# Attention's weighted sums with the layer-normed rows as weights, in two column halves of TensorE

### Which function is being tuned?

```python
def _L0_attn_ref(inputs):              # inputs: the layer-normed rows, [8, 1024, 64]
    scores = jnp.einsum('bnd,bmd->bnm', inputs, inputs) / jnp.sqrt(d_k)
    weights = jax.nn.softmax(scores, axis=-1)
    context = jnp.einsum('bnm,bmd->bnd', weights, inputs)
    return context
...
h = _L0_tok_ref(x, ...)
h = h + _L0_attn_ref(_layernorm(h, axis=-1))
h = h + _L0_ffn_ref(_layernorm(h, axis=-1), ...)
h = h + _L1_attn_ref(_layernorm(h, axis=-1), ...)   # silu, 5-tap convolution, silu, scan, projection
h = h + _L1_ffn_ref(_layernorm(h, axis=-1), ...)
```

### What does the change do?

The weighted sums are turned round: the 128x64 layer-normed rows of a key tile are the weights, and 512 exponentials move. Even key tiles write partitions 0 to 63 of a bank, odd ones 64 to 127; the two query halves go to two banks. ScalarE copies the sums to SBUF, and eight f32 matmuls with the sums as weights and a "fold" matrix (two identities one above the other) moving turn them back and add the two halves. The sums of the softmax come from the exponentials' own accumulation: scores are symmetric in query and key, so a sum over the 1024 queries of a key row is that row's softmax sum. The ring has eight buffers; attention runs in batches of four steps. The turned rows of the group before now come after the eighth weighted sum and twelve scores, its input projection after all of attention; the division by the sums is one piece, behind the convolution; and the output projection's half that needs no scan is put ahead of it.

```diff
+        exps = [ering[:, k, :] for k in range(4)] + [
+            idx_all[:, k // 2, 2 * SEQ + k % 2 * SEQ:2 * SEQ + (k % 2 + 1) * SEQ].bitcast(F32) for k in range(4)]
+        rowsum = sb("rowsum", [P, 2, T])
+        fold = sb("fold", [P, D])
...
-        SSM_AT = 7
+        BATCH = 4
...
-            def exponentials(q, first, last, earlier=True):
-                for i in range(first, last):
+            def exponentials(q, batch, earlier=True):
+                for i in range(batch * BATCH, (batch + 1) * BATCH):
                     act.wait_ge(s_ready, q.count(SJ, i + 1))
-                    if i >= 4 or earlier:
-                        act.wait_ge(pv_done, q.count(SJ, i - 3))
-
-                    act.activation(ering[:, i % 4, :], wide[i % 4][:, :], ACT.Exp, scale=D ** -0.5).then_inc(exp_done, 1)
+                    if i >= 8 or earlier:
+                        act.wait_ge(pv_done, q.count(SJ, i - 7))
+                    act.activation(exps[i % 8], wide[i % 4][:, :], ACT.Exp, scale=D ** -0.5,
+                                   accum_out=rowsum[:, i // T, i % T:i % T + 1]).then_inc(exp_done, 1)
+
+            def context_sums(q, g):
+                s = parity(q)
+                if q.i is None and q.n == LAST:
+                    act.wait_ge(rows_ready, 1)
+                act.wait_ge(pv_done, q.count(SJ, (g + 1) * T))
+                act.activation(ctx_t[s][:, g * 512:(g + 1) * 512], outp[s if g == 0 else 1 - s][:, :],
+                               ACT.Copy).then_inc(ctx_summed, 1)
...
                 if front:
                     evacuate(q, 0)
-                    exponentials(q, 0, SSM_AT + 3, earlier=back)
+                    for batch in range(3):
+                        exponentials(q, batch, earlier=back)
+                    context_sums(q, 0)
                 if back:
                     evacuate(prev, 2)
                 if front:
-                    exponentials(q, SSM_AT + 3, SSM_AT + 4, earlier=back)
+                    exponentials(q, 3, earlier=back)
+                    context_sums(q, 1)
                 if back:
                     silu1(prev)
-                if front:
-                    exponentials(q, SSM_AT + 4, 2 * T, earlier=back)
...
             def weighted(q, i):
                 s = parity(q)
                 m, g = i % T, i // T
+                half = slice(m % 2 * D, (m % 2 + 1) * D)
                 pe.wait_ge(exp_done, q.count(SJ, i + 1))
-                if m == 0 and g == 1:
-                    pe.wait_ge(ctx_done, q.count(2, 1))
-                for n in range(4):
-                    last = pe.matmul(outp[s][:, n * W65:(n + 1) * W65], ering[:, i % 4, n * P:(n + 1) * P],
-                                     xn[s][:, m, :], start=(m == 0 and n == 0), stop=(m == T - 1),
-                                     skip_group_check=True)
-                last.then_inc(pv_done, 1)
-
-            def attention(q, earlier, beside):
-
-                lag = 2
-                for i in range(SJ + lag):
-                    if i < SJ:
-                        scores(q, i, earlier)
-                    if i >= lag:
-                        weighted(q, i - lag)
-                        beside(i - lag)
+                pe.matmul(outp[s if g == 0 else 1 - s][half, :], xn[s][:, m, 0:D], exps[i % 8],
+                          start=(m < 2), stop=(m >= T - 2)).then_inc(pv_done, 1)
+
+            def attention(q, earlier, back):
...
+                batch(score, 0)
+                batch(score, 1)
+                batch(weigh, 0)
+                batch(score, 2)
+                batch(weigh, 1)
+                if back:
+                    transposes(q.before(), 2)
+                batch(score, 3)
+                batch(weigh, 2)
+                batch(weigh, 3)
+                if back:
+                    ssm_in(q.before())
+                context_turned(q, back)
+
+            def context_turned(q, back):
+                s = parity(q)
+                pe.wait_ge(ctx_summed, q.count(2, 2))
+                if back:
+                    pe.wait_ge(silu1_done, q.count(2, 0))
+                for t in range(T):
+                    last = pe.matmul(trp[0][:, t * D:(t + 1) * D], ctx_t[s][:, t * P:(t + 1) * P], fold[:, :],
+                                     start=True, stop=True)
+                last.then_inc(ctx_ready, 1)
...
             def ssm_out(q):
 
                 s = parity(q)
+                pe.wait_ge(silu2_done, q + 1)
+                for t in range(T):
+                    pe.matmul(outp[s][:, t * D:(t + 1) * D], ysilu[s][:, t * P:(t + 1) * P], ssm_w2d[:, :],
+                              start=(t == 0), stop=False, skip_group_check=True)
                 pe.wait_ge(scan_done, q + 1)
                 for t in range(T):
-                    pe.matmul(outp[s][:, t * D:(t + 1) * D], gst[:, s, t * P:(t + 1) * P], ssm_w2bc[:, :],
-                              start=True, stop=False)
-                    last = pe.matmul(outp[s][:, t * D:(t + 1) * D], ysilu[s][:, t * P:(t + 1) * P], ssm_w2d[:, :],
-                                     start=False, stop=True)
+                    last = pe.matmul(outp[s][:, t * D:(t + 1) * D], gst[:, s, t * P:(t + 1) * P], ssm_w2bc[:, :],
+                                     start=False, stop=(t == T - 1), skip_group_check=True)
                 last.then_inc(mout_ready, 1)
...
-            def context(q, g):
-
-                s = parity(q)
-                dve.wait_ge(pv_done, q.count(SJ, (g + 1) * T))
-                o = outp[s][:, 0:4 * W65].rearrange("p (t d) -> p t d", d=W65)
-                step(dve.reciprocal(stat[:, 4, 0:4], o[:, :, D]))
-                step(dve.tensor_tensor(xc[:, 0:4, :], o[:, :, 0:D], bc(stat[:, 4, 0:4].unsqueeze(2), [P, 4, D]), ALU.mult))
-                dve.sem_inc(ctx_done, 1)
-                step(dve.tensor_tensor(h[s][:, 4 * g:4 * g + 4, :], h[s][:, 4 * g:4 * g + 4, :], xc[:, 0:4, :], ALU.add))
+            def context(q):
+
+                s = parity(q)
+                dve.wait_ge(ctx_ready, q + 1)
+                step(dve.tensor_tensor(stat[:, 4, :], rowsum[:, 0, :], rowsum[:, 1, :], ALU.add))
+                step(dve.reciprocal(stat[:, 4, :], stat[:, 4, :]))
+                step(dve.tensor_tensor(xc[:, :, :], trp[0][:, :].rearrange("p (t d) -> p t d", d=D),
+                                       bc(stat[:, 4, :].unsqueeze(2), SH), ALU.mult))
+                step(dve.tensor_tensor(h[s][:, :, :], h[s][:, :, :], xc[:, :, :], ALU.add))
...
                     split(2, 1 - s)
-                if front:
-                    context(q, 0)
                 if back and s == 0:
                     top_two(prev.before())
                 if back:
                     convolution(prev)
                 if front:
-                    context(q, 1)
+                    context(q)
                 if back:
                     scan(prev)
```

More of the change, by code:

```diff
@@ L162, in lm_tower @@
         moe_w1f = h_all[:, TH:, :].rearrange("p t d -> p (t d)")[:, 0:STAGE_E * HID2]
+        ctx_t = [ht[:, s, 0, :] for s in range(2)]
         yconv = [ht[:, s, 0, :] for s in range(2)]
@@ L219, in lm_tower @@
         LN = ("attention", "experts8", "ssm", "router")
-        hot_ready, ctx_done = sem("hot_ready"), sem("ctx_done")
+        hot_ready, ctx_summed, ctx_ready = sem("hot_ready"), sem("ctx_summed"), sem("ctx_ready")
         xn_ready = [sem(f"xn_ready_{name}") for name in LN]
@@ L409, in _ @@
             sp.wait_ge(hot_ready, SEQS)
+            sp.wait_ge(pv_done, SEQS * SJ)
             sp.dma_start(moe_b2.rearrange("p e d -> p (e d)"),
@@ L716, in weighted, with batch, score, weigh @@
                 m, g = i % T, i // T
+                half = slice(m % 2 * D, (m % 2 + 1) * D)
                 pe.wait_ge(exp_done, q.count(SJ, i + 1))
-                if m == 0 and g == 1:
-                    pe.wait_ge(ctx_done, q.count(2, 1))
-                for n in range(4):
-                    last = pe.matmul(outp[s][:, n * W65:(n + 1) * W65], ering[:, i % 4, n * P:(n + 1) * P],
-                                     xn[s][:, m, :], start=(m == 0 and n == 0), stop=(m == T - 1),
-                                     skip_group_check=True)
-                last.then_inc(pv_done, 1)
-            def attention(q, earlier, beside):
-                lag = 2
-                for i in range(SJ + lag):
-                    if i < SJ:
-                        scores(q, i, earlier)
-                    if i >= lag:
-                        weighted(q, i - lag)
-                        beside(i - lag)
+                pe.matmul(outp[s if g == 0 else 1 - s][half, :], xn[s][:, m, 0:D], exps[i % 8],
+                          start=(m < 2), stop=(m >= T - 2)).then_inc(pv_done, 1)
+            def attention(q, earlier, back):
+                def batch(f, b):
+                    for i in range(b * BATCH, (b + 1) * BATCH):
+                        f(i)
+                def score(i):
+                    scores(q, i, earlier)
```

(8 more changed lines are left out.)

### Where does the old version spend its time?

How to read it: one execution, slowest core, us unless ns; L and a number is a source line. 1 busy time by engine, 2 the same in 40 slices (tenths; PEclk the granted TensorE clock), 3 DMA queues, 4 the chain that set the end, 5 groups by cost and what they waited for, 6 DMA issues and landing times. The chain is left out here.

```text
span 1066.4 us, 16485 instructions
## 1 busy us (share of the span) xinstructions
PE 725.2 (68%) x4499; PEld 546.4 (51%) x4502; DVE 639.2 (60%) x1760; ACT 313.0 (29%) x600; POOL 311.6 (29%) x290
## 2 busy tenths in 40 slices
PE   0556478898969889788984588534399979993000
PEld 0443256476556565565762166221398969893000
DVE  4345988787867887687879777856721111115111
ACT  0222044263343352442630244112133323331000
POOL 0045550000000000000000057740277537733774
PEclk9977767997987889879978587855556565656555
DMA  2953400100001000000010000010133334432111
GB/s 55 377 103 69 68 3 1 21 2 21 1 0 20 0 0 20 1 0 0 0 79 0 1 17 24 26 34 0 26 106 106 108 83 105 109 99 79 36 34 38
DMA packets 80753, 49.93 MB, mean 47 GB/s; under 512 B 54592, under 2 KB 73408, under 8 KB 79552
## 3 DMA queue, kind: packets, MB, share of 16 engines
q1 hardware_dynamic: 72512, 40.99, 14.6%
q0 software_dynamic: 8192, 8.40, 2.9%
HBM read 17.87 MB, written 23.10 MB: 38 GB/s over the span
## 5 line engine op out<-in xcount | busy, mean ns | idle before, releaser
L499 POOL DMA_INDIRECT xs_dram<-xn_all,x_rows x128 | 128.4, 1003 | 568.2 <-DVEq L1228 529.8
L721 PEld LDWEIGHTS outp<-xn,ering 128*128 128x128 f32 x1024 | 141.7, 205 | 23.2 <-issue 5.0
L1274 DVE TENSOR_TENSOR ering<-outp,idx_all 128x64 f32<-128x64 f32 x256 | 40.3, 218 | 163.4 <-PE outp L894 163.0
L721 PE MATMUL outp<-xn,ering 128*128 128x65 f32 x1024 | 136.1, 282 | 1.1 <-ACT ering L548 0.6
L894 PE MATMUL outp<-moe_w,ht 128*128 x512 | 114.8, 401 | 16.3 <-DVEq L1264 8.3
L765 PE MATMUL wide<-ffn_wd,ht 128*128 128x512 f32 x256 | 122.2, 629 | 0.0
L894 PEld LDWEIGHTS outp<-moe_w,ht 128*128 128x128 f32 x512 | 106.5, 308 | 24.0 <-issue 23.9
L639 ACT ACTIVATE ht<-wide,moe_b 128x128 f32<-128x128 f32 x256 | 73.0, 368 | 150.0 <-PE wide L688 146.3
L688 PE MATMUL wide<-ering,moe_w 128*128 128x128 f16 x768 | 96.2, 300 | 10.9 <-DVEq L1221 5.1
L535 ACT ACTIVATE xt<-trp 128x512 f16<-128x512 f16 (+1 forms) x56 | 34.2, 656 | 230.0 <-PE trp L677 230.0
L677 PE MATMUL trp<-ident,xs 128*128 128x128 f16 x384 | 37.9, 264 | 93.3 <-DVEq L1021 58.4
(11 more groups left out here) (195 smaller groups left out, 1075.1 us busy)
## 6 DMA issues: line engine op xcount, KB each, us to landing
xs_dram<-xn_all SPq DMA_DIRECT2D x8, 1024.0 KB, 15.3
ys_dram<-ering SPq DMA_DIRECT2D x64, 128.0 KB
idx_all<-idx_dram SPq DMA_DIRECT2D x8, 512.0 KB, 5.2
h_all<-in_L_ffn_W SPq DMA_DIRECT2D x8, 512.0 KB, 7.1
idx_all<-in_L_ffn_b SPq DMA_DIRECT2D x1, 2048.0 KB, 7.0
xs_dram<-xn_all,x_rows POOLq DMA_INDIRECT x128, 2.1
out<-h_all SPq DMA_DIRECT2D x8, 256.0 KB, 2.6
ering<-xs_dram SPq DMA_TRANSPOSE x64
```

What stands on the lines that cost most here:

```text
L499: pool.indirect_dma_start(out=xs_dram[half][:, :], out_offset=bass.IndirectOffsetOnAxis(ap=x_rows[half][:, k, t:t + 1], axis=0), in_=xn_al ...
L721: last = pe.matmul(outp[s][:, n * W65:(n + 1) * W65], ering[:, i % 4, n * P:(n + 1) * P], xn[s][:, m, :], start=(m == 0 and n == 0), stop= ...
```

### What were the times without the change?

| | |
|---|---|
| time, median of 3 | 1067.11 us |
| the profiled execution's own time, and its span | 1068.32 us, 1066.4 us |
| busy: TensorE matmul, weight load | 725.2 us (68%), 546.4 us (51%) |
| busy: VectorE, ScalarE, GpSimd | 639.2 us (60%), 313.0 us (29%), 311.6 us (29%) |
| mean granted clock of TensorE | 0.729 of full speed |
| weighted sums (line 721), 1024 matmul records | 136.1 us |
| scores (lines 709 and 711), 256 records | 56.2 and 56.3 us |
| exponentials (line 548), 128 | 75.1 us |

### Did it help?

The edit cost 2.4% of the run time.

The kernel after the change takes 1092.36 us (median of 4 runs, 1090.45 to 1094.41) beside 1067.08 us before; the ratio is 1.0239, 95% interval 1.0219 to 1.0260: slower by 25 us. The prediction was 1089 us.

The account below looks back on a forecast made before the run. The bound was the input projection's place in TensorE's order, not TensorE's total work: odd groups 21 us plus even groups 5 us, less 3 us in the first, given as +21 to +23 us, 1089 us, range 1062 to 1124.

Parts of the forecast that it names:

- the wait for the layer norm as the place where the saved attention time ends: TensorE in odd groups: cheaper attention only lengthens an existing wait for VectorE, which had idled TensorE 3.78 us before.
- the 6.5 us foreseen: Attention on TensorE, each group: about 6.5 us less work if the two column halves overlap.
- the shorter tail of the output projection is hidden behind VectorE's next layer norm: End of the output projection: its shortening gains nothing, since VectorE's layer norm covers it; no size given.
- the overlap of the column halves: Weighted sums: 0.44 us per step if halves overlap, held likelier; otherwise 0.88, about 8 us lost per group, about 1125 us.
- an odd group at 5.4 us later: Turned rows to scan: four scores and eight sums delay the convolution 5 us, context adds 0.4; four groups, 21 us.
- 0.4 us for the context: VectorE between convolution and scan: context, now wholly behind the convolution, adds 0.4 us.
- an even group at 1.5 us: Even groups, which have no wait for the layer norm: 1.5 us later each, three groups, 5 us.
- the first group, which has no state space layer beside it, gain 3 us: First group, with nothing behind its attention: gains 3 us.
- 21.6 + 4.5 - 3 = 23 us foreseen: Whole kernel: odd groups' loss plus even groups' loss less the first group's gain, stated as +21 to +23 us.
- part of the odd groups' loss to the low clock behind the wait: TensorE after the 5 to 7 us wait: clock is low, so scores take 3.4 us, sums about 2.5 and 1.7.
- the low clock is the greater part of the loss (1078 us or less): Rival in the follow-up with extra matmuls during odd groups' wait: keeping the clock up gives 1078 us or less; no chance given.

### Why was the prediction right, and where its terms were off?

The kernel became slower, from 1067.08 to 1092.36 us, because the change moved the state space layer's input projection behind the last four scores and eight weighted sums of attention. The chain that ends last in a unit is: layer norm on VectorE, turned rows and input projection on TensorE, SiLU, convolution, SiLU, scan. Whatever TensorE does between turned rows and projection lies on it, whereas the end of attention lies on it only if it comes after the convolution. With the projection and its SiLU alone put right behind the turned rows, all of the new form kept, the kernel took 1069.44 us: 22.9 of the 25.3 us were the order. With the projection and its SiLU alone moved behind attention in the old form it took 1115.4 us, 48 us more than before.

Point by point:

- *The prediction read the wait for the layer norm as the place where the saved attention time ends.* Right in the main. Attention lost about 5.5 us of TensorE work in a group (16 steps of 0.93 us instead of 1.27, at the high clock), a little less than the 6.5 us foreseen, and the wait for the layer norm grew. These are TensorE's waits of before, of after, and with the projection early, 200 to 560 us (engine line waited for: us, times, longest):

```profile
PE trp L677 <- DVEq L1021: 10.6, 2, 5.3
```

```profile
PE trp L692 <- DVEq L1055: 28.4, 8, 7.5
```

```profile
PE trp L691 <- DVEq L1053: 35.2, 9, 8.8
```

  Each sum covers all turned rows, not those of the state space layer alone. Row by row, the state space layer's are 10.6 us before, 16.9 after (6.57, 2.08, 7.53 and 0.67) and 19.6 with the projection early. The rest, 11.5 and 15.6 us, is the wait for the layer norm behind the scan, which shows no such wait before.

- *It said that the shorter tail of the output projection is hidden behind VectorE's next layer norm.* Right: the experts' turned rows come 9.36 us after the start of the scan (326.12 to 335.48), beside 9.29 before (316.52 to 325.81), and TensorE waits for them where it was busy before:

```profile
335.48 1.01 PE L692 MATMUL trp<-ident,xs 128*128 128x128 f16 x8 [3.10 <-DVEq L1055]
```

- *It took the overlap of the column halves for likelier than not.* Right: eight records of 512 f32 columns (four sums) take 1.87 us, and 3.58 us when neighbours write the same half, which cost the kernel another 21 us (1113.45 us). The Trainium skill, page "TensorEngine Tiling (Array Packing)", section "Key Properties", states that different tiles can execute weight loads and matmuls in parallel. The trace agrees: the pair of column tiles was 1.91 times as fast.

- *It priced an odd group at 5.4 us later (3.4 us for the scores at the low clock, 2.5 and 1.7 us for the sums, 0.4 us for the context).* The mechanism was right, the size a little high: the four odd groups added 2.9, or 3.6 when the earlier start of unit 1 (130.06 instead of 130.76 us) is counted, then 4.1, 4.8 and 4.9 us, 17.4 in all and not 21.6. In one of these groups the scores took 3.21 us (307.58 to 310.79), the eight sums 3.59 us (to 314.38) and not 4.2. The projection ran at the low clock before (2.77 us, right after the wait) and now at the high one (1.47 us), but the copy and the table load on ScalarE take this up: from its start to the convolution it is 3.35 us, 3.53 before. Up to the convolution the four groups lost 4.0 to 5.4 us, 4.7 on average, near the 5 foreseen. The 0.4 us for the context has the wrong sign: from the convolution to the scan an odd group takes 8.20 to 8.39 us, 8.60 to 8.83 before, because before VectorE waited 1.0 to 1.3 us there for the last of the slower sums, and now it does not wait for them. The row of before:

```profile
315.18 0.18 DVE L1035 RECIPROCAL stat<-outp 128x4 f32<-128x4 f32 x1 [1.28 <-PE outp L721]
```

- *It priced an even group at 1.5 us.* This is the term mis-sized most: they added 2.6, 4.3 and 2.0 us, 8.9 in all and not 4.5. In the first of them 5.86 us pass from turned rows to projection (228.01 to 233.87) instead of 1.90 (226.68 to 228.58), 4.0 us more, and the turned rows had come only 1.6 us nearer to the first score (11.8 us instead of 13.4), with twelve scores ahead of them instead of ten; VectorE's layer norm ends there too (228.03 us), so still cheaper work would have brought them no nearer. That makes 2.4 us, with 2.6 measured. In the even group that added 4.3 us TensorE also waited 2.08 us for that layer norm, and the scores behind it ran at half the clock (0.43 us from record to record instead of 0.21):

```profile
381.40 0.73 PE L692 MATMUL trp<-ident,xs 128*128 128x128 f16 x8 [2.08 <-DVEq L1055]
...
382.71 0.63 PE L724 MATMUL wide<-hots,xt 128*128 128x512 f16 x1
383.13 0.63 PE L726 MATMUL wide<-hots,xt 128*128 128x512 f16 x1
```

- *It let the first group, which has no state space layer beside it, gain 3 us.* It gained 0.7 us: the next unit starts at 130.06 instead of 130.76 us. Attention itself gained what was foreseen, for the experts' turned rows come at 83.43 instead of 86.97 us, 3.5 us sooner. The trace of after shows where it goes: VectorE's work on the gates begins 3.5 us sooner (95.69 instead of 99.22 us) but ends only 0.5 us sooner, since two of its small instructions last as long as the GpSimd instructions beside them, which prepare weights and come at nearly the same time in both kernels. The second one took 0.22 us before, when GpSimd was idle. No run has tried it.

```profile
97.84 4.07 POOL L492 TENSOR_TENSOR h_all<-h_all,moe_w 128x2048 f32<-128x2048 f32 x1
97.99 3.97 DVE L1085 TENSOR_SCALAR gate<-fd 128x64 f32<-128x64 f32 x1
101.97 1.89 POOL L488 CAST moe_w<-h_all 128x2048 bf16<-128x2048 f32 x1
102.00 1.95 DVE L1086 TENSOR_TENSOR gate<-gate,rank_e 128x64 f32<-128x64 f32 x1
```

- The terms, 21.6 + 4.5 - 3 = 23 us foreseen, came out at 17.4 + 8.9 - 0.7 = 25.6 us up to the last scan of a unit with attention. Two errors of about 4 us in opposite directions hide in a total that is off by 3 us: the path and the order were read rightly, but that the sum comes so near is in part luck.

- *It gave part of the odd groups' loss to the low clock behind the wait.* Right, and the smaller part: with the clock kept up by idle work in odd groups, the stretch from turned rows to projection is 1.4 to 2.6 us shorter there (7.5 us in four groups, of 18.6 us by which these stretches had grown). The kernel takes 1088.41 us, 3.95 us less than the changed one, and the intervals of the two overlap, so the gain in the whole time is not shown; that the low clock is the greater part of the loss (1078 us or less) is excluded.

What stays open is why the new form, with the order put right, is only level with the kernel before (ratio 1.0008, 0.9985 to 1.0032). The trace points at the second end of the same chain: VectorE then waits 1.4 to 2.8 us in each of the seven units for the turned sums (15.0 us in all), where before it waited 0.6 to 1.3 us for the last sums (6.7 us in all), and it does the whole context ahead of the scan. No run has isolated it. The other parts of the new order, the undivided context and the output projection's half put ahead, were not tried alone either.

### What carries over to other kernels?

In a software pipeline, ask first which instruction of the engine feeds the chain that ends last, and count what stands ahead of it; a cheaper piece of work on the same engine is worth nothing if a reordering that comes with it puts more in front of that instruction. When a rewrite brings a new form and a new order, time each alone: here the order cost 23 us, and the form with the projection right behind the turned rows cost nothing measurable. A saving that ends in an existing wait shows up as that wait grown longer, and the low clock behind the wait is a further, smaller price (7.5 us here by the traces, 4 us by the medians and not clear of the noise). A gain early in the program can be lost to work on another engine that keeps its own time.

### What did the runs show of the hardware?

Two f32 matmuls of 64 weight columns, written to partitions 0 to 63 and 64 to 127, overlap almost wholly (0.47 us for each 512-column matmul of two records instead of 0.90). With four matmuls for the lower half followed by four for the upper, the overlap is seen only around the boundary, where the records of the two halves alternate: the eight take 5.35 us, twice 3.58 if nothing overlapped. The exponential with an accumulated sum leaves ScalarE an extra record of 0.19 to 0.22 us, but the next exponential starts under it: back to back they start 0.57 us apart (293.92, 294.49), beside about 0.51 before (three in 1.62 us from 308.99), so the sums came almost free. Timeline of the kernel after:

```profile
293.92 0.59 ACT L553 ACTIVATE idx_all<-wide 128x512 f32<-128x512 f32 x1
...
294.39 0.20 ACT L553 ACTIVATION_READ_ACCUMULATOR idx_all<-wide 128x1 f32 x1
294.49 0.60 ACT L553 ACTIVATE idx_all<-wide 128x512 f32<-128x512 f32 x1
```
